# Attention with a bias and a mask: scores computed twice, by queries and by keys, with the maximum carried through DRAM

## The chip, the core and the metric

One core of a Trainium2 chip runs the whole program. The metric is the time of one launch on the device, in microseconds. The engines are TensorE (PE), VectorE (DVE), ScalarE (ACT), GpSimd (POOL) and SyncE (SP), which here only issues transfers.

## The reference

```python
# x, ctx: (8, 512, 256) fp32; 16 heads of 16; relative_bias (1, 16, 512, 512), shared by the batches
q = split_heads(layernorm(x) @ Wq.T + bq); k, v = split_heads(ctx @ Wk.T + bk), split_heads(ctx @ Wv.T + bv)
scores = q @ k.T / 4 + relative_bias
scores = where(key_padding_mask[:, None, None, :], scores, -inf)
x = x + tanh(g_xattn) * (softmax(scores) @ v -> (8, 512, 256)) @ Wo.T + bo    # bo inside the gate
p = layernorm(x) @ U1                    # 256 -> 64
x = x + tanh(g_ffn) * ((gelu(p @ V1 + b1) @ U2) @ V2 + b2)    # 64 -> 1024 -> 64 -> 256
```

There are 16 heads x 8 batches = 128 score matrices of 512 x 512, that is 512 tiles of 128 x 512. Projections and scores are held close to fp32 by splitting numbers into a high part and a rest.

## The kernel before, in words

Each engine has its own queue, written out by hand in five blocks, with semaphores between them; loops of the hardware (`turns`) repeat a body. Three stages follow each other.

*Projections*, over eight batches. TensorE turns weights and context by matmuls with an identity (`turn_weight`, `turn_tokens`), VectorE normalises x, and `by_tokens` (values) and `by_width` (keys, queries) do three fp32r matmuls for each product. Queries and keys are split into three bf16 parts and stored to DRAM (`qk_parts`). For each head `load_stacks` brings them back as stacks of 96 rows, with a row for the mask, so that one bf16 matmul of 97 rows gives a score tile.

*Attention*, in 128 slots (two heads x eight batches a turn, eight turns). For a slot `scores` makes four tiles with queries on the partitions; VectorE (`bias_scores`, L771) adds the bias from SBUF, stores the sum to `t_sb` and takes the maximum of each row in the same instruction; GpSimd (L458) and ScalarE (L589) subtract the maximum, two tiles each; TensorE turns the tiles by sixteen fp32 matmuls with the identity (`turn_scores`, L1018), so that keys are on the partitions; ScalarE takes exponentials (`exponentials`, L620), and `weigh` (L1031) multiplies by the values, four batches side by side in columns of 32. One more column of ones gives the sum of the exponentials. Four slots' output is turned (`read_values`), divided (`divide` on GpSimd), turned back (`turn_values`) and stored by SyncE. Scores run five slots ahead of `weigh`.

*Tail*: output projection, residual, second layer norm and feed-forward for each batch (`finish`). For each of eight f, `up` makes 128 rows, ScalarE the gelu, `down` (L1093) a matmul of 64 columns.

Within an engine the order is that of the text: an instruction that waits holds all that stand behind it.

Of the kernel before, what the change touches and what calls it, by code (L numbers as in the profile page):

```python
# [5 lines left out]
F32 = mybir.dt.float32  # L6
# [6 lines left out]
P = 128  # L13
# [6 lines left out]
TERMS = 6  # L20
ROWS = TERMS * DH
QUERY_PARTS = [(0, 3), (1, 2), (2, 1)]
KEY_PARTS = [(0, 3), (0, 2), (0, 1)]
# [4 lines left out]
GROUP = 4  # L28
VW = 32
SLOTS = 2 * B  # L30
TURNS = H // 2
GROUPS = SLOTS // GROUP
AHEAD_T = GROUP
AHEAD_S = AHEAD_T + 1
EARLY = 6
MROW = ROWS


PV_FREE = 1
T_FREE = 4  # L40
O_STORES = 16 * GROUP
WARM_UP = 14
WEIGHT_ORDER = (2, 1, 0, 3)
FF_BANKS = 3
STACKS = 16 * (len(QUERY_PARTS) + len(KEY_PARTS))
BATCH_LOADS = 16 * 2
# [3 lines left out]
def flamingo_kernel(nc, x, ctx_in, mask, g_xattn, g_ffn, rel_bias, Wq, bq, Wk, bk, Wv, bv, Wo, bo,  # L50
                    U1, V1, b1, U2, V2, b2, out, qk_parts, values):

    with ExitStack() as ctx:
# [8 lines left out]

        ident = sb("ident", [P, P])
        wT_h = sb("wT_h", [P, 4, J, D], F32R)
        wT_l = sb("wT_l", [P, 4, J, D], F32R)
# [14 lines left out]
        rstd = sb("rstd", [P, TT])  # L94


# [15 lines left out]

        v1_raw = y_out[:, 0].rearrange("p t d -> p (t d)")
        u1_raw = y_out[:, 1, 0, :].rearrange("p (j r) -> p j r", j=J)


        v_all = sb("v_all", [P, H, B * TT, DH])
        bias_sb = sb("bias_sb", [P, 2, TT, S])
        q_st = sb("q_st", [P, 2, B * S], BF16)
        k_st = sb("k_st", [P, 2, B * S], BF16)  # L120
        v_win = sb("v_win", [P, 2, B * TT, VW])
        o_sb = sb("o_sb", [P, 2, S])
        o_turned = sb("o_turned", [P, S // VW, VW])
        o_recip = sb("o_recip", [P, S // VW])
        mx = sb("mx", [P, 2, TT])
        mask_u8 = o_sb[:, :, :].rearrange("p u s -> p (u s)").bitcast(U8)


        with ExitStack() as phase:
            x_in = sb("x_in", [P, 2, TT, D], stack=phase)  # L130
            c_in = sb("c_in", [P, 2, TT, D], stack=phase)
            xT_h = sb("xT_h", [P, J, S], F32R, stack=phase)
            xT_l = sb("xT_l", [P, J, S], F32R, stack=phase)
            cT_h = sb("cT_h", [P, J, S], F32R, stack=phase)
            cT_l = sb("cT_l", [P, J, S], F32R, stack=phase)
            zf = sb("zf", [P, 2, J, S], stack=phase)
            parts = sb("parts", [P, 2, 2, 3 * J, S], BF16, stack=phase)
            w_raw = sb("w_raw", [P, 4, J, D], stack=phase)
        with ExitStack() as phase:
            p_sb = sb("p_sb", [P, 2 * GROUP, TT, S], stack=phase)  # L140
            t_sb = sb("t_sb", [P, 2, TT, S], stack=phase)

        passed_sp = sem("passed_sp")
        passed_dve = sem("passed_dve")
        ident_zero = sem("ident_zero")
        ident_done = sem("ident_done")
        win_zero = sem("win_zero")  # L150
        eps_done = sem("eps_done")
        weights_in = [sem(f"weights_in{w}") for w in range(4)]
        biases_in = sem("biases_in")
        consts_in = sem("consts_in")
        mask_in = sem("mask_in")
        bq_scaled = sem("bq_scaled")
# [4 lines left out]
        wt_done = sem("wt_done")  # L161
        wt_high = sem("wt_high")
        wt_low = sem("wt_low")
        ffn_high = sem("ffn_high")
        mask_done = sem("mask_done")
        mask_copied = sem("mask_copied")
# [7 lines left out]
        ctx_turned = sem("ctx_turned")  # L174
# [8 lines left out]
        qk_copied = [sem("q_copied"), sem("k_copied")]  # L183
        rest_done = [sem("q_rest"), sem("k_rest")]
        middle_done = [sem("q_middle"), sem("k_middle")]
        split_done = [sem("q_split"), sem("k_split")]
        parts_stored = [[sem(f"parts_stored{z}{u}") for u in range(2)] for z in range(2)]

        stack_early = sem("stack_early")
        stack_in = [sem(f"stack_in{u}") for u in range(2)]  # L190
        bias_in = [sem(f"bias_in{u}") for u in range(2)]
        scores_done = sem("scores_done")
        biased = sem("biased")
        lowered_pool = sem("lowered_pool")
        lowered_act = sem("lowered_act")
        turned = sem("turned")
        exp_done = sem("exp_done")
        v_window = sem("v_window")
# [7 lines left out]
        n_loaded = [sem(f"n_loaded{u}") for u in range(2)]  # L206
        n_high = sem("n_high")
# [26 lines left out]
        c_v = ctx_in.rearrange("b (t p) d -> b p t d", p=P)  # L234
        out_v = out.rearrange("b (t p) d -> b p t d", p=P)
        bias_v = rel_bias.rearrange("o h (t p) k -> (o h) p t k", p=P)
        parts_v = qk_parts.rearrange("z (j p) k s -> z p k j s", p=P)
        values_v = values.rearrange("b (j p) s -> b p j s", p=P)

        def turns(eng, n, body):  # L240

            with eng.Fori(0, n - 1) as i:
                body(i, False)
            body(n - 1, True)

        def turns_left(eng, n, body):

            with eng.Fori(0, n - 2) as i:
                body(i, 2)
            for left in (1, 0):  # L250
                body(n - 1 - left, left)
# [10 lines left out]
        def head_and_batch(s):  # L262

            return s % SLOTS // B, s % B

        block = ctx.enter_context(nc.Block())


        @block.sync
        def _(sp):  # L270
# [890 lines left out]
```

## Time and profile before

| | |
|---|---|
| median of three runs | 806.72 us (806.18 to 807.65) |
| the profiled execution | 808.95 us |
| its span, from first to last instruction | 807.1 us |
| mean granted clock of TensorE | 0.972 |
| busy: PE, DVE, ACT, POOL | 742.0, 566.6, 549.4, 406.1 us |
| moved by DMA | 82.78 MB |

The page of the profile gives busy time and share of each engine, the span in forty slices, the transfers, the chain of work that ended last and the costliest groups of instructions. A group's line names line, engine, operation, output and inputs, the count, the busy time and mean duration, and what ended the idle time before it. Matmuls overlap, so the distance between two starts tells more than the duration of one.

### The profile page before, as it was taken

The page shows a single profiled execution, that of the slowest core. Times are in us where ns is not written, and L with a number is a line of the kernel's source. Part 1 is how long each engine was busy: PE and PEld are TensorE (multiplying, and loading weights), DVE is VectorE, ACT ScalarE, POOL GpSimd, SP SyncE. Part 2 cuts the span into 40 slices and gives each one's busy share as a digit, 9 for nine tenths or more (in the row PEclk, how much of TensorE's full clock was granted, in tenths as well). Part 3 has the DMA queues.
Part 4 walks back from the last instruction along what each step waited for, and adds up shares of the span by engine and source line. Part 5 has one row for each costly group of instructions (what it writes and reads, how often), then busy time and mean ns, then how long its engine had stood idle before and what let it go on. Part 6 is the DMA issues. An engine that isn't in the chain of part 4 may idle for free.

```text
span 807.1 us, 16187 instructions
## 1 busy us (share of the span) xinstructions
PE 742.0 (92%) x4750; PEld 466.9 (58%) x4750; DVE 566.6 (70%) x1427; ACT 549.4 (68%) x722; POOL 406.1 (50%) x380
## 2 busy tenths in 40 slices
PE   6798967999899999999999899999999379999997
PEld 5677855566566556556565565566565245555552
DVE  4999958677677777687778678777776365655541
ACT  2486749688688788688788778878888034545433
POOL 2555635466455556456556556565654254343310
PEclk9999989999999999999999999999999779999999
DMA  5586382455163362451551633623620312222201
GB/s 189 165 260 223 122 260 96 89 138 121 25 143 86 58 142 71 74 130 24 133 119 30 138 88 56 144 78 65 143 40 11 108 59 79 78 78 78 78 27 52
DMA packets 54602, 82.78 MB, mean 103 GB/s; under 512 B 8626, under 2 KB 38866, under 8 KB 51667
## 3 DMA queue, kind: packets, MB, share of 16 engines
q1 hardware_dynamic: 46866, 74.89, 36.0%
q10 hardware_dynamic: 7680, 7.34, 3.0%
q14 instruction: 44, 0.35, 0.2%
q8 instruction: 12, 0.20, 0.1%
HBM read 61.22 MB, written 20.97 MB: 102 GB/s over the span
## 4 chain that ended last, share of the span: by engine, by line
PE 74%; DVE 9%; issue 6%; DMA 4%; ACT 2%; POOL 2%; SPq 1%; DVEq 0%; ACTq 0%; POOLq 0%
PE ps L1018 26%; PE ps L973 14%; PE ps L1031 13%; PE ps L1093 7%; PE ps L925 5%; PE ps L1086 5%; DVE zf L722 2%; DMA k_st<-qk_parts_dram 2%; DVE x_in L704 2%; PE ps L1126 2%; DVE t_sb L771 1%; PE ps L1076 1%; DVE stats L693 1%; DMA qk_parts_dram<-parts 1%; DVE v_all L729 1%
## 5 line engine op out<-in xcount | busy, mean ns | idle before, releaser
L771 DVE CUSTOM_DVE_ANT_0 t_sb<-ps,bias_sb 128x512 f32<-128x512 f32 x512 | 335.9, 685 | 130.0 <-PE ps L973 110.8
L458 POOL TENSOR_TENSOR t_sb<-mx,t_sb 128x512 f32<-128x512 f32 x256 | 261.2, 1042 | 201.5 <-DVE mx L771 201.5
L620 ACT ACTIVATE p_sb<-ps 128x1024 f32<-128x1024 f32 x256 | 258.9, 1012 | 26.0 <-PE ps L1018 26.0
L1018 PE MATMUL ps<-ident,t_sb 128*128 128x128 f32 x2048 | 273.5, 277 | 0.6 <-ACT t_sb L589 0.3
L1018 PEld LDWEIGHTS ps<-ident,t_sb 128*128 128x128 f32 x2048 | 240.5, 143 | 26.9 <-issue 11.4
L589 ACT ACTIVATE t_sb<-t_sb,mx 128x512 f32<-128x512 f32 x256 | 180.2, 716 | 77.4 <-DVE mx L771 77.4
L973 PE MATMUL ps<-k_st,q_st 97*128 97x512 bf16 x512 | 177.5, 387 | 22.9 <-DVE mx L771 14.1
L1031 PE MATMUL ps<-p_sb,v_win 128*32 128x512 f32 x1024 | 135.7, 604 | 0.5 <-ACT p_sb L620 0.5
L973 PEld LDWEIGHTS ps<-k_st,q_st 97*128 97x128 bf16 x512 | 49.7, 98 | 133.0 <-DVE mx L771 120.9
L673 ACT ACTIVATE hT<-ps,b_col 128x512 f32<-128x512 f32 x64 | 42.3, 687 | 47.1 <-PE ps L1086 47.0
L417 POOL TENSOR_TENSOR rstd<-mv,eps_pow 128x4 f32<-128x4 f32 x16 | 8.7, 546 | 102.4 <-DVE mv L698 102.4
L1093 PE MATMUL ps<-hT,u_sb 128*64 128x512 f32 x128 | 58.3, 614 | 0.0
L1031 PEld LDWEIGHTS ps<-p_sb,v_win 128*32 128x32 f32 x1024 | 20.6, 108 | 53.5 <-issue 41.9
L424 POOL TENSOR_TENSOR parts<-zf,parts 128x1024 bf16<-128x1024 f32 x14 | 33.9, 2435 | 18.5 <-ACT parts L530 18.5
L771 DVE DVE_READ_ACCUMULATOR2_ANT mx<- 128x1 f32 x512 | 42.3, 83 | 0.0
L1086 PEld LDWEIGHTS ps<-pT,v_h 128*128 128x128 f32 x64 | 12.0, 187 | 36.9 <-issue 32.5
L925 PE MATMUL ps<-wT_h,n_h 128*128 128x256 f32 x64 | 20.2, 315 | 14.2 <-DVE n_l L687 10.5
L704 DVE TENSOR_SCALAR xn<-x,mv,rstd 128x256 f32<-128x256 f32 x32 | 25.1, 841 | 11.3 <-POOL rstd L419 11.3
L1086 PE MATMUL ps<-pT,v_h 128*128 128x512 f32 x64 | 29.7, 464 | 2.8 <-DVE pT L687 2.8
L687 DVE TENSOR_TENSOR xnT_l<-ps,xnT_h 128x512 fp32r<-128x512 f32 x16 | 10.4, 687 | 29.5 <-ACT xnT_h L530 29.5
L704 DVE TENSOR_SCALAR x_in<-x_in,mv,rstd 128x256 f32<-128x256 f32 x32 | 29.9, 995 | 1.3 <-POOL rstd L419 1.3
L466 POOL TENSOR_TENSOR o_turned<-o_turned,o_recip 128x256 f32<-128x256 f32 x32 | 19.9, 622 | 21.8 <-DVE o_recip L816 21.8
(97 smaller groups left out, 836.0 us busy)
## 6 DMA issues: line engine op xcount, KB each, us to landing
bias_sb<-xattn_relative_bias_dram SPq DMA_DIRECT2D x16, 1024.0 KB, 6.1
qk_parts_dram<-parts SPq DMA_DIRECT2D x16, 768.0 KB, 4.2
q_st<-qk_parts_dram SPq DMA_DIRECT2D x15, 384.0 KB, 7.5
k_st<-qk_parts_dram SPq DMA_DIRECT2D x15, 384.0 KB, 9.6
x_in<-in_x_dram ACTq DMA_DIRECT2D x8, 512.0 KB, 4.6
values_dram<-o_sb SPq DMA_DIRECT2D x128, 32.0 KB, 1.6
n_in<-values_dram SPq DMA_DIRECT2D x8, 512.0 KB, 4.2
x<-in_x_dram SPq DMA_DIRECT2D x8, 512.0 KB, 5.2
```

What stands on the lines that cost most here:

```text
L458: ins = nc.gpsimd.tensor_tensor(t_sb[:, s % 2, t, :], mx[:, s % 2, t:t + 1].broadcast_to([P, S]), t_sb[:, s % 2, t, :], ALU.subtract)
L589: ins = nc.scalar.activation(t_sb[:, s % 2, t, :], t_sb[:, s % 2, t, :], ACT.Identity, bias=mx[:, s % 2, t:t + 1], scale=-1.0)
L620: nc.scalar.activation(p_sb[:, s % (2 * GROUP), 2 * p:2 * p + 2, :], ps[:, 2 + 2 * p:4 + 2 * p, :], ACT.Exp, scale=-1.0).then_inc(exp_done, 1)
L673: nc.scalar.activation(hT[:, f, :], ps[:, 4 + f % FF_BANKS, :], ACT.Gelu_apprx_tanh, bias=b1_col[:, f:f + 1]).then_inc(gelu_done, 1)
L704: ins = nc.vector.tensor_scalar(dst[:, t, :], src[:, t, :], mv[:, t, 0:1], rstd[:, t:t + 1], ALU.subtract, ALU.mult)
L771: nc.vector.tensor_tensor_reduce(out=t_sb[:, s % 2, t, :], in0=ps[:, t % 2, :], in1=bias_sb[:, u, t, :], scale=1.0, scalar=LOWEST, op0=ALU ...
L925: ins = nc.tensor.matmul(dst, a, b, start=(n == 0), stop=(n == len(terms) - 1))
L973: nc.tensor.matmul(ps[:, t % 2, :], q_st[0:MROW + 1, u, lo:lo + P], k_st[0:MROW + 1, u, b * S:(b + 1) * S], start=True, stop=True).then_in ...
L1018: ins = nc.tensor.transpose(ps[:, 2 + k, t * P:(t + 1) * P], t_sb[:, w, t, k * P:(k + 1) * P], ident[:, :])
L1031: ins = nc.tensor.matmul(ps[VW * g:VW * (g + 1), bank, :], v_win[:, h, (first + g) * TT + t, :], p_sb[:, (s - t + g) % (2 * GROUP), t, :], ...
L1086: ins = nc.tensor.matmul(ps[:, 4 + f % FF_BANKS, :], v1[:, f * P:(f + 1) * P], pT[:, :], start=(n == 0), stop=(n == 1))
L1093: return nc.tensor.matmul(ps[lo:lo + RANK, 7, :], u2_sb[:, f, :], hT[:, f, :], start=(f < 2), stop=(f >= FJ - 2))
```

## The change

Host side, before the launch: context, the four weights and a second copy of the bias (`bias_turned`) are laid out transposed. In the kernel:

- Queries and keys are split into two fp32r parts instead of three bf16 parts. Stacks have 49 rows (three products and the mask) and stand twice, at partitions 0 and 64, for a batch b and b + 4: two matmuls as row tiles. There are four stack buffers, each for half a head (a *step* e of 32: four batches).
- A *unit* is one tile of queries (or keys) of two batches; 256 units of two tiles, eight units a step. `scores(i)` and `bias_scores(i)` find the maxima only (the sums in `t_sb` are never read).
- The maxima of a step are subtracted inside the matmul, by rows of -1 in the key stack: `split_m` (GpSimd) splits them in two parts, `turn_m` (VectorE) turns them, `store_m` and `load_m` (SyncE) bring them through DRAM into two rows of `q_st`.
- `turned_scores(n)` computes the scores again with keys on the partitions, 51 rows: scores, mask, minus the maximum. Before it `add_bias(n)` puts the transposed bias into the same PSUM bank by matmuls of 96 rows with three stacked identities; the bias is split into three bf16 parts by GpSimd (`split_bias`) and restacked by `load_turn`.
- ScalarE's exponentials read the PSUM banks directly. Nothing is turned and nothing subtracted. ScalarE issues the stores of the output.
- All loops are written out. In the tail, `down_pair` issues the two matmuls of f and f + 1 one after the other.

The core of the diff, new lines, in the order of the file:

```diff
+SIDE = 64
+STEPS = 2 * H
+UNITS = 8 * STEPS
+PERIODS = UNITS // 2
+AHEAD = 14
+STACKS = 4
...
+            for e in range(STEPS):
+                h = e // 2
+                if e + 3 < STEPS:
+                    if e:
+                        sp.wait_ge(turned_done, 8 * e)
+                    load_stack(e + 3)
+                if e + 1 < STEPS:
+                    store_m(e + 1)
+                    load_m(e + 1)
+                if e % 2 == 0 and h + 1 < H:
+                    if h:
+                        sp.wait_ge(turned_done, 16 * h)
+                    load_turn(h + 1)
+                    if h + 2 < H:
+                        load_raw(h + 2)
+                        sp.wait_ge(biased, 32 * (h + 1))
+                        load_bias(h + 2)
...
+            split_m(0)
+            for e in range(STEPS):
+                h = e // 2
+                if e + 1 < STEPS:
+                    split_m(e + 1)
+                if e:
+                    divide(e - 1)
+                if h + 2 < H:
+                    split_bias(h + 2, e % 2)
+            divide(STEPS - 1)
...
+            for n in range(UNITS):
+                exponentials(n)
+                if n % 8 == 7 and n >= 15:
+                    store_values(n // 8 - 1)
...
+            for w in range(PERIODS + 1):
+                for i in (2 * w + AHEAD, 2 * w + AHEAD + 1):
+                    if i < UNITS:
+                        bias_scores(i)
+                    if i % 8 == 6 and 8 <= i - 6 < UNITS + 8 and i >= 16 and i // 8 - 1 < STEPS:
+                        turn_m(i // 8 - 1)
+                if w >= 4 and w % 4 == 0:
+                    read_values(w // 4 - 1)
+                    invert_sums(w // 4 - 1)
+                if w >= 5 and w % 4 == 1:
+                    turn_values(w // 4 - 1)
...
+            def turned_scores(n):
+                e, kt, pair = n // 8, n % 8 // 2, n % 2
+                u = e % STACKS
+                if n % 8 == 0:
+                    pe.wait_ge(m_in[e % 2], M_LOADS * (e // 2 + 1))
...
+            for w in range(PERIODS):
+                if 2 * w + AHEAD < UNITS:
+                    scores(2 * w + AHEAD)
+                turned_scores(2 * w)
+                add_bias(2 * w + 1)
+                turned_scores(2 * w + 1)
+                if 2 * w + AHEAD + 1 < UNITS:
+                    scores(2 * w + AHEAD + 1)
+                if w:
+                    weigh(w - 1)
+                if w + 1 < PERIODS:
+                    add_bias(2 * w + 2)
```

`store_m(e)` waits for `turn_m(e)`, which waits for `split_m(e)`; `load_m(e)` waits for the landing of `store_m(e)` and is two transfers; `load_turn(h)` waits for both halves of `split_bias(h)` and is four transfers; `load_stack` is eight. `split_bias(h, 0)` waits for `load_raw(h)` and is eight operations on 128 x 512; `turn_values(e)` waits for `divide(e)`, and `divide(e)` for `read_values(e)` and `invert_sums(e)`.

## Rows read from the trace of the kernel before

**Rows 1.** The page, busy time and share of the span and instructions of each engine.
```profile
PE 742.0 (92%) x4750; PEld 466.9 (58%) x4750; DVE 566.6 (70%) x1427; ACT 549.4 (68%) x722; POOL 406.1 (50%) x380
```

**Rows 2.** Busy time by stage: stretch, length, each engine's us, clock, DMA share, GB/s.
```profile
0.00:142.00 142.00, 113.92 (x654) 93.46 (x654) 113.92 (x199) 88.83 (x124) 72.65 (x57) 0.96 0.60 187
142.00:628.00 486.00, 472.75 (x3472) 288.44 (x3472) 362.43 (x1071) 389.45 (x493) 276.01 (x289) 0.99 0.40 89
628.00:656.00 28.00, 11.27 (x53) 10.83 (x54) 14.57 (x22) 2.25 (x3) 12.31 (x7) 0.63 0.22 75
656.00:807.00 151.00, 144.04 (x573) 74.14 (x571) 75.67 (x136) 68.91 (x103) 45.12 (x28) 1.00 0.22 71
```

**Rows 3.** Timeline of TensorE in one slot: start, us, line, operation, count.
```profile
301.25 0.60 PE L973 MATMUL ps<-k_st,q_st 97*128 97x512 bf16 x2
301.78 1.07 PE L1031 MATMUL ps<-p_sb,v_win 128*32 128x512 f32 x8
302.78 0.39 PE L973 MATMUL ps<-k_st,q_st 97*128 97x512 bf16 x1
...
305.06 0.60 PE L973 MATMUL ps<-k_st,q_st 97*128 97x512 bf16 x2
```

**Rows 4.** Timeline of TensorE, two fp32r matmuls of the projections.
```profile
93.58 0.39 PE L925 MATMUL ps<-cT_h,wT_h 128*128 128x512 f32 x1
93.81 0.39 PE L925 MATMUL ps<-cT_l,wT_h 128*128 128x512 f32 x1
```

**Rows 5.** Timeline of VectorE, two tiles of biased scores in a row.
```profile
301.82 0.69 DVE L771 CUSTOM_DVE_ANT_0 t_sb<-ps,bias_sb 128x512 f32<-128x512 f32 x1 [0.69 <-PE ps L973]
302.44 0.08 DVE L771 DVE_READ_ACCUMULATOR2_ANT mx<- 128x1 f32 x1
302.44 0.69 DVE L771 CUSTOM_DVE_ANT_0 t_sb<-ps,bias_sb 128x512 f32<-128x512 f32 x1
```

**Rows 6.** Transfers by form: issuing queue, count, KB each, median us to landing.
```profile
values_dram<-o_sb SPq DMA_DIRECT2D x128, 32.0 KB, 1.6
q_st<-q_st SPq DMA_DIRECT2D x1, 8.0 KB, 4.4
```

**Rows 7.** Timeline of SyncE's queue, the issue of three stack loads.
```profile
161.36 2.08 SPq L283 DMA_DIRECT2D q_st<-qk_parts_dram  x3
```

**Rows 8.** Timeline of TensorE at the start of attention, with the idle time before.
```profile
114.19 1.01 PE L973 MATMUL ps<-k_st,q_st 97*128 97x512 bf16 x2 [5.19 <-DMA k_st<-qk_parts_dram]
```

**Rows 9.** Stretches with the granted clock (third number from the end).
```profile
118.00:120.00 2.00, 2.00 (x6) 1.61 (x5) 1.59 (x5) 0.86 (x2) 0.00 (x0) 0.52 1.00 355
120.00:122.00 2.00, 1.72 (x10) 0.92 (x9) 1.76 (x4) 1.76 (x4) 0.13 (x1) 1.00 0.01 3
646.00:654.00 8.00, 4.39 (x19) 4.16 (x20) 6.32 (x12) 0.37 (x1) 5.81 (x6) 0.50 0.00 0
```

**Rows 10.** Stretches while stacks and bias are loaded: the last number is GB/s.
```profile
164.00:166.00 2.00, 2.00 (x17) 1.03 (x14) 1.78 (x5) 1.59 (x3) 1.31 (x2) 1.00 1.22 383
170.00:172.00 2.00, 2.00 (x19) 1.02 (x17) 1.59 (x8) 1.89 (x3) 1.07 (x2) 1.00 1.05 176
```

**Rows 11.** Groups by line and form: count, busy us, mean ns, idle before.
```profile
L458 POOL TENSOR_TENSOR t_sb<-mx,t_sb 128x512 f32<-128x512 f32 x256 | 261.2, 1042 | 201.5 <-DVE mx L771 201.5
L424 POOL TENSOR_TENSOR parts<-zf,parts 128x1024 bf16<-128x1024 f32 x14 | 33.9, 2435 | 18.5 <-ACT parts L530 18.5
L453 POOL COPY v_win<-v_all 128x512 f32 x14 | 8.6, 613 | 0.0
L466 POOL TENSOR_TENSOR o_turned<-o_turned,o_recip 128x256 f32<-128x256 f32 x32 | 19.9, 622 | 21.8 <-DVE o_recip L816 21.8
L812 DVE STREAM_TRANSPOSE o_turned<-ps 128x512 f32<-128x512 f32 x32 | 22.7, 711 | 1.5 <-PE ps L1031 1.5
```

**Rows 12.** Timeline of TensorE: last values of attention, and the feed-forward.
```profile
624.01 3.64 PE L1031 MATMUL ps<-p_sb,v_win 128*32 128x512 f32 x32 [0.30 <-ACT p_sb L620]
...
717.00 1.07 PE L1093 MATMUL ps<-hT,u_sb 128*64 128x512 f32 x2
...
718.67 1.07 PE L1093 MATMUL ps<-hT,u_sb 128*64 128x512 f32 x2
```

More of the change, by code:

```diff
@@ L122, in flamingo_kernel @@
+        turn_1 = sb("turn_1", [96, TT, TT * S], BF16)
+        p_sb = sb("p_sb", [P, RING, 2, S])
         o_sb = sb("o_sb", [P, 2, S])
         o_turned = sb("o_turned", [P, S // VW, VW])
[L124 to L138, printed above, removed]
@@ L466, in divide @@
+            def divide(e):
+                pool.wait_ge(recip_done, e + 1)
                 nc.gpsimd.tensor_tensor(o_turned[:, :, 0:DH], o_turned[:, :, 0:DH],
@@ L1051, in attend @@
-            def attend(i, last):
-                for s in range(SLOTS - GROUP if last else SLOTS):
-                    more = not (last and s + AHEAD_S >= SLOTS)
-                    if more:
-                        scores(i, s + AHEAD_S, 0)
-                        scores(i, s + AHEAD_S, 1)
-                    weigh(i, s)
-                    if more:
-                        scores(i, s + AHEAD_S, 2)
-                    turn_scores(i, s + AHEAD_T, 0)
-                    if more:
-                        scores(i, s + AHEAD_S, 3)
-                    for k in range(1, TT):
-                        turn_scores(i, s + AHEAD_T, k)
@@ new lines, in _, with scores @@
+            pe.wait_ge(w_low, 1)
+            project_values(0)
+            turn_tokens(0)
+            pe.wait_ge(w_low, 3)
+            for i in range(B):
+                project_keys(i)
+                project_queries(i)
+                if i + 1 < B:
+                    turn_tokens(i + 1)
+                    project_values(i + 1)
+            def scores(i):
+                e, qt, pair = i // 8, i % 8 // 2, i % 2
+                u = e % STACKS
+                if i % 8 == 0:
+                    pe.wait_ge(stack_in[u], STACK_LOADS * (e // STACKS + 1))
+                if i:
+                    pe.wait_ge(biased, 2 * i - 1)
+                for s in range(2):
+                    at = SIDE * s
+                    nc.tensor.matmul(ps[:, (2 * i + s) % S_BANKS, :], q_st[at:at + ROWS_S, u, pair, qt * P:(qt + 1) * P],
+                                     k_st[at:at + ROWS_S, u, pair, :], start=True, stop=True).then_inc(scores_done, 1)
@@ new lines, in add_bias @@
+            def add_bias(n):
+                h, kt = n // 16, n % 8 // 2
+                if n % 16 == 0:
+                    pe.wait_ge(turn_in[h % 2], TURN_LOADS * (h // 2 + 1))
+                if n >= 2:
+                    pe.wait_ge(exp_done, n - 1)
+                for s in range(2):
+                    for c in range(TT):
+                        nc.tensor.matmul(ps[VW * c:VW * (c + 1), T_BANK + 2 * (n % 2) + s, :], ident_3[:, :],
+                                         turn[h % 2][:, c, kt * S:(kt + 1) * S], start=True, stop=False)
@@ new lines, in weigh @@
+            def weigh(w):
+                e, kt = w // 4, w % 4
+                h = e // 2
+                pe.wait_ge(exp_done, 2 * w + 2)
+                if kt == 0 and e:
+                    pe.wait_ge(o_read, e)
+                for g in range(4):
+                    pair, s = g // 2, g % 2
+                    b = pair_batches(e, pair)[s]
+                    ins = nc.tensor.matmul(ps[VW * g:VW * g + VC, O_BANK, :], v_all[:, h, TT * b + kt, :],
+                                           p_sb[:, (2 * w + pair) % RING, s, :], start=(kt == 0), stop=(kt == TT - 1))
+                ins.then_inc(pv_done, 1)
```

1216 lines of the change are left out of this document (565 added, 651 removed).

## The prediction

> **What bounds the kernel now.** I read the page's busy shares first [rows 1], then the busy time by stage [rows 2], then the timeline of TensorE in one attention slot [rows 3]. The reader should see three stages: projections to about 142 us, attention from 142 to 628, the tail with the feed-forward from 628 to 807. In attention TensorE is busy 473 of 486 us at full clock, VectorE 362, ScalarE 389, GpSimd 276 [rows 2]. One slot (one head of one batch, four 128x512 score tiles) starts at 301.25 and the next at 305.06: 3.81 us, with TensorE never idle inside it [rows 3]. So attention is bound by TensorE, and the sixteen fp32 turnings of a slot are what is large in it: after scores and values take 0.5 and 1.0 us, the other 2.3 us are turnings with two score matmuls between them.
>
> **What the change takes away.** The turnings of scores (2048), the subtraction of the maximum (256 each on ScalarE and GpSimd), the turnings of weights and context. If nothing else limited it, what would attention cost? A period w of the new loop does the work of one slot: four score tiles by queries, four by keys, sixteen bf16 matmuls that put the bias into PSUM, four value matmuls.
> - An fp32r matmul of 512 columns starts 0.23 us after the one before [rows 4]. Row tiles side by side appear in no row. Bounds: two for one, 0.23, or one after the other, 0.46. Four column tiles do run side by side: the eight value matmuls (two passes of four) take 1.0 us, where one alone lasts about 0.6 [rows 3]. I take 0.23 a pair: 4 pairs, 0.9 us. By the Trainium skill (TensorEngine Tiling, Key Properties) different tiles run in parallel, of which no trace here shows the row kind; by that page this term is 0.9, by tiles in turn 1.8.
> - Sixteen bias matmuls, four at a time, one pass each: 4 x 0.23 = 0.9. Values 0.9.
> - A change of shape costs about 0.1: scores follow values 1.0 us after their start, where two passes of 0.43 are 0.86 [rows 3]. Five of them, 0.6.
>
> Sum 3.3 us a period (3.2 to 4.2, the upper end with row tiles in turn). VectorE needs less: 0.62 us from one tile's start to the next [rows 5], 2.5 a period, plus, once in four periods, two transposes of 0.71 and a reciprocal. Four periods make a step e (half a head, eight units): 13.3 us, against 15.2 for four slots now. That would be the whole gain, and it is not what I expect.
>
> **The wait that the change adds, in each of 32 steps.** The maxima now travel: `turn_m(e)` on VectorE, `store_m(e)` to DRAM, `load_m(e)` back as two rows of `q_st`, and only then may `turned_scores(8e)` run. Where does each stand in its queue? VectorE does `turn_m(e)` after `bias_scores(8e+14)` (index i = 8k+6, k = e+1). TensorE does `scores(8e+14)` immediately before `turned_scores(8e)`, both at w = 4e. So the fourteen units of lead are used up: the round trip begins only when TensorE has nothing ahead of the waiting matmul. Behind it on TensorE stand `scores(8e+15)`, the bias matmuls and `weigh`; so VectorE and ScalarE stand too. Its price, by the nearest transfers [rows 6]: a 32 KB store lands in 1.6 us, a copy into one row of `q_st` in 4.4. Store 2.0, SyncE's pick-up 0.1, first load's issue 0.6 (three stack issues take 2.08) [rows 7], second issue and landing 3.3: 6.0 us; bounds 3.9 (both at 1.6) and 9.7 (both at 4.4). I lean to the lower row for the store, which has 128 rows over many DMA engines, and between the rows for the load. The Trainium skill (DMA: Bandwidth & Descriptors, Why a DMA increments its semaphore by 16 and not by 1) lets a copy whose slowest dimension is 2 use two engines; that speaks for a slow load and no run here shows it.
>
> A cycle, from one `store_m` to the next, is then 6.0, TensorE from `turned_scores(8e)` to `scores(8e+22)` 4 x 3.3 + 0.2, landing of the last tiles and two of VectorE's 1.9, `turn_m` 0.2: 21.5 us. TensorE idles some 7 us in it. What follows idle time is in the trace: after a wait of 5.19 us that ended at 114.2 the granted clock was 0.50 until about 119 and 1.00 from 120 [rows 8, 9]. Five us at the lower level (1.2 GHz) do half the work: +2.5. **24 us** a plain cycle.
>
> **A second wait, in fourteen of the odd steps.** For even e = 2h, SyncE issues `load_raw(h+2)` after `load_m(e+1)` and `load_turn(h+1)`. GpSimd's queue has `split_bias(h+2, 0)`, which waits for that load, ahead of `split_m(e+2)` and `divide(e)`. VectorE's `turn_values(e)` at w = 4e+5 waits for that `divide`, with `bias_scores(8e+26)` and all later units behind it. So from `store_m(e+1)`: two loads of m issued 3.3; then 1.57 MB of bias thirds and 1.05 MB raw at about 300 GB/s (2 us windows show 383 to 176) [rows 10] 8.7, landing 1.0: 13.0 (11 to 18.5). GpSimd's eight operations: four copies at 0.61, four subtractions at 1.04 to 1.22 (half of 2435 ns), 0.1 of waiting each: 7.8 [rows 11]. `split_m` and `divide` 1.2, `turn_values` 0.7 [rows 11]: VectorE is free at 22.7. TensorE has waited by then, and from `scores(8e+27)` to `scores(8e+30)` needs 5.5, with half clock 8; last tiles and `turn_m` 1.6. **32 us** for such a cycle (26 to 42). The steps for h = 14 and 15 have no such load.
>
> **Stages around it.** Projections: no turnings of context and weights, but the split parts are now two fp32 parts instead of three bf16. The traffic to the first step is 16.8 MB of parts, 8.4 of x and context, 1.1 of weights, 4.2 of biases, 1.6 of thirds, 3.1 of stacks: 35.2 MB. Now the stage moves 187 GB/s at a DMA share of 0.60 [rows 2], so some 310 at full share: 113 us. VectorE's work is no longer than that by my count. Then the last store (5), eight stack issues (5), landing (3), ten units of scores and bias work (about 10 with the start of the stage): the first `store_m` near 140 us, where attention's steady part starts now too. Bounds 125 to 160.
>
> The tail: from the last exponential at about 625 [rows 12] to 807 is 182 us. The start of it (batch 0's path to the first gelu) keeps its length: its stores and loads stand behind the last exponential as now. New in it is `down_pair`: two 64-column tiles one after the other. Now one f takes 1.67 us (717.00 to 718.67) [rows 12], two 3.33. After: four fp32r matmuls 0.93, the pair side by side 0.86, two changes of shape 0.24, half a us of waiting for the second gelu: 2.5. Saved 0.8 x 3.5 a batch, 23 us for eight (0 to 27): 159.
>
> Last two steps: no scores are left (units end at 256), `turn_m(31)` is at once, 27 us together.
>
> **Sum.** 140 + 14 x 32 + 16 x 24 + 27 + 159 = 1158; around the span lie 1.85 us (808.95 against 807.1), so 1160 us. The profiled execution stands 0.3% above the median of 806.72, which is far below my errors.
>
> **The rivals.**
> 1. The load of raw bias is hidden: all thirty cycles are plain. For it: SyncE could have it landed sooner, GpSimd has time over. Against it: its place behind `load_m(e+1)` is fixed by the order. 140 + 30 x 24 + 27 + 159 + 2 = 1048 us. Chance 0.17.
> 2. TensorE is slower than I take it: row tiles run in turn (period 4.2, cycles 27.5 and 34, 1240 us with the rest as above), or the clock never comes back after the waits (period 6.5, cycles 34 and 35, 1370 us). For it: at 646 to 654 us waits and work in turn left the clock at 0.50 [rows 9]. Against: the work between waits is 14 us long here, and 5 us brought it back. Chance 0.18.
> 3. The other side: the maxima's round trip is covered by work, as fourteen units ahead suggest, and the raw load too; then cycles are TensorE's 13.6 us: 140 + 30 x 13.6 + 27 + 159 + 2 = 736 us, faster. The point from which it decides: the kernel is faster if a mean cycle is below (806.7 - 328) / 30 = 16.0 us, and TensorE's 13.6 leave 2.4 us for the round trip, less than two landings at 1.6. For it: nothing but the lead in units. Chance 0.03.
> 4. The change doesn't do what it says (VectorE or GpSimd slower on the new forms so that they set the period): 1250 to 1350. Chance 0.02.
>
> **How the numbers follow.** Forecast 0.60, rivals 0.17, 0.18, 0.03, 0.02. Range: from 1015 (rival 1 with a short round trip) to 1320 (rival 2 in the middle); outside lie the rest of rival 2, rival 3 and an extreme of the bounds. A measurement of this kernel can tell 0.2% from no change. Faster by more than that 0.03, within it 0.01, slower 0.96.
>
> **What the profile after would show.** TensorE waiting 32 times or nearly for a DMA into `q_st`, 6 to 9 us each time or more; VectorE's `turn_values` waiting for GpSimd some 14 times; GpSimd waiting for the DMA into `raw_t`; steps of attention alternating long and short; granted clock below 0.9 in attention; the feed-forward at about 16 us a batch. I am wrong if TensorE has no wait on the m rows, or if cycles are alike; wrong in size if the round trip is 4 or 9 us instead of 6.

## The result, and the profile after

The changed kernel takes **1273.58 us** in the median (1264.83 to 1276.23, 4 runs) against 807.18 us (806.18 to 812.63, 4 runs) for the kernel before on the same chip: a ratio of 1.5738, 95% interval 1.5631 to 1.5844. The forecast was 1160 us with a range of 1015 to 1320. The profiled execution took 1264.83 us, its span is 1262.9 us; numbers below are from it. Its mean granted clock is 0.727.

First the page: busy time and share of each engine, the granted clock in forty slices (in tenths).

```profile
PE 842.3 (67%) x5182; PEld 339.2 (27%) x5182; DVE 572.6 (45%) x1467; ACT 360.5 (29%) x409; POOL 350.2 (28%) x431
PEclk8797756867666666676757566666666577889999
```

TensorE was busy 92% of 807 us before [rows 1] and is busy 67% of 1263 us now. It issues only 432 matmuls more, but its busy time is 100 us longer, since the clock stands at 0.5 to 0.7 through attention. No engine is the bound any more.

The stages, from windows as in [rows 2] (stretch, length, busy time of the five engines, clock, DMA share, GB/s):

```profile
0.00:167.00 167.00, 100.39 (x484) 81.01 (x484) 106.08 (x198) 31.95 (x46) 77.54 (x81) 0.80 0.66 211
167.00:1094.00 927.00, 611.01 (x4076) 176.88 (x4076) 376.47 (x1113) 259.49 (x256) 218.96 (x317) 0.67 0.34 88
1094.00:1130.00 36.00, 18.27 (x84) 13.90 (x84) 20.81 (x34) 10.92 (x15) 12.56 (x9) 0.76 0.32 100
1130.00:1263.00 133.00, 112.59 (x541) 67.44 (x540) 69.22 (x125) 58.15 (x93) 41.15 (x25) 1.00 0.23 72
```

Attention was 486 us and is 927: nearly all of the loss. What did the engines wait for in it? The view of waits (engine, operation, what released it: us in total, times, longest):

```profile
POOL parts_t L442 <- DMA raw_t<-in_bias_turned_dram: 414.1, 14, 30.8
PE ps L927 <- DMA q_st<-m_rows_dram: 176.7, 30, 6.3
DVE o_sb L749 <- POOL o_turned L465: 148.8, 16, 11.7
PE ps L906 <- DVE mx L725: 145.4, 26, 11.3
```

TensorE stands 30 times, 5.9 us each, for the maxima that come back through DRAM. It stands another 145 us for VectorE, which stands for GpSimd, which stands 14 times for the raw bias: the two waits of the prediction. The starts of `store_m` on SyncE's queue measure the cycles (start, us of issuing, line). Here are a long one, 671.58 to 708.91, and a plain one, 708.91 to 732.99:

```profile
671.58 0.34 SPq L291 DMA_DIRECT2D m_rows_dram<-m_turned  x1
673.02 1.35 SPq L298 DMA_DIRECT2D q_st<-m_rows_dram  x2
674.47 4.66 SPq L274 DMA_DIRECT2D turn<-parts_t  x4
679.18 1.99 SPq L269 DMA_DIRECT2D raw_t<-in_bias_turned_dram  x1
...
708.91 0.34 SPq L291 DMA_DIRECT2D m_rows_dram<-m_turned  x1
...
732.99 0.34 SPq L291 DMA_DIRECT2D m_rows_dram<-m_turned  x1
```

Most cycles are within 0.2 us of 37.3 and 24.1 in turn. The long one is closed by GpSimd, whose timeline is:

```profile
688.40 1.17 POOL L442 CAST parts_t<-raw_t 128x512 bf16<-128x512 f32 x2 [29.95 <-DMA raw_t<-in_bias_turned_dram]
...
695.07 0.20 POOL L459 CAST m_parts<-mx 128x16 fp32r<-128x16 f32 x1
...
695.53 0.62 POOL L465 TENSOR_TENSOR o_turned<-o_turned,o_recip 128x256 f32<-128x256 f32 x1
```

and by VectorE behind it, whose `turn_values` ends a wait of 9.97 us and whose `turn_m` follows 12.5 us later:

```profile
696.18 0.71 DVE L749 STREAM_TRANSPOSE o_sb<-o_turned 128x512 f32<-128x512 f32 x1 [9.97 <-POOL o_turned L465]
708.68 0.21 DVE L733 STREAM_TRANSPOSE m_turned<-m_parts 128x32 f32<-128x32 f32 x1
```

TensorE in both (its two pauses of 8.85 and 5.86 us, then one period at the lower clock and one at the full):

```profile
697.54 0.80 PE L906 MATMUL ps<-k_st,q_st 49*128 49x512 f32 x2 [8.85 <-DVE mx L725]
...
713.27 0.80 PE L927 MATMUL ps<-q_st,k_st 51*128 51x512 f32 x2 [5.86 <-DMA q_st<-m_rows_dram]
...
718.81 0.79 PE L906 MATMUL ps<-k_st,q_st 49*128 49x512 f32 x2
719.41 0.63 PE L927 MATMUL ps<-q_st,k_st 51*128 51x512 f32 x2
...
724.38 0.50 PE L906 MATMUL ps<-k_st,q_st 49*128 49x512 f32 x2
724.72 0.40 PE L927 MATMUL ps<-q_st,k_st 51*128 51x512 f32 x2
725.05 0.61 PE L917 MATMUL ps<-turn,ident 96*32 96x512 bf16 x8
...
726.27 1.05 PE L940 MATMUL ps<-p_sb,v_all 128*17 128x512 f32 x8
...
727.69 0.50 PE L906 MATMUL ps<-k_st,q_st 49*128 49x512 f32 x2
```

The clock (third number from the end) over the same stretch:

```profile
710.00:712.00 2.00, 0.00 (x0) 0.00 (x0) 0.00 (x0) 0.00 (x0) 0.00 (x0) 0.56 0.01 1
...
722.00:724.00 2.00, 2.00 (x14) 0.50 (x16) 1.80 (x5) 0.80 (x1) 0.00 (x0) 0.52 0.00 0
724.00:726.00 2.00, 2.00 (x25) 0.72 (x16) 1.21 (x4) 0.84 (x1) 0.00 (x0) 1.00 0.03 8
```

A period is 3.31 us at full clock (724.38 to 727.69) and about 5.6 at half. Of the 19.5 us between the return of the maxima and the next `turn_m`, the first 10.5 run at half clock.

### The profile page after: what moved, and what is told of

It reads as the page before. It is cut to its first block, busy times and chain, and to the rows that moved or that the text cites. A ratio compares the mean times of both kernels' runs of the same rounds, so it can differ in the third digit from the quotient of the medians.

```text
span 1262.9 us, 14519 instructions
## 1 busy us (share of the span) xinstructions
PE 842.3 (67%) x5182; PEld 339.2 (27%) x5182; DVE 572.6 (45%) x1467; ACT 360.5 (29%) x409; POOL 350.2 (28%) x431
## 4 chain that ended last, share of the span: by engine, by line
PE 45%; DMA 21%; SPq 10%; POOL 8%; DVE 6%; issue 6%; ACT 3%; ACTq 0%; DVEq 0%
PE ps L940 11%; DMA raw_t<-in_bias_turned_dram 10%; PE ps L917 10%; PE ps L906 7%; PE ps L927 7%; SPq L274 6%; DMA x_in<-in_x_dram 4%; PE ps L839 4%; DMA m_rows_dram<-m_turned 3%; DMA q_st<-m_rows_dram 3%; PE ps L996 3%; POOL raw_t L445 2%; SPq L298 2%; ACT hT L622 2%; PE ps L990 2%
## 5 line engine op out<-in xcount | busy, mean ns | idle before, releaser
L725 DVE CUSTOM_DVE_ANT_0 t_sb<-ps,bias_q 128x512 f32<-128x512 f32 x512 | 332.9, 688 | 371.5 <-PE ps L906 366.0
L927 PE MATMUL ps<-q_st,k_st 51*128 51x512 f32 x512 | 155.3, 603 | 176.7 <-DMA q_st<-m_rows_dram 176.7
L906 PE MATMUL ps<-k_st,q_st 49*128 49x512 f32 x512 | 152.3, 591 | 149.6 <-DVE mx L725 145.4
L917 PE MATMUL ps<-turn,ident 96*32 96x512 bf16 x2048 | 210.5, 495 | 0.0
L940 PE MATMUL ps<-p_sb,v_all 128*17 128x512 f32 x1024 | 198.8, 861 | 0.1
L442 POOL CAST parts_t<-raw_t 128x512 bf16<-128x512 f32 x64 | 37.9, 621 | 414.1 <-DMA raw_t<-in_bias_turned_dram 414.1
L927 PEld LDWEIGHTS ps<-q_st,k_st 51*128 51x128 f32 x512 | 63.2, 244 | 269.9 <-DMA q_st<-m_rows_dram 186.1
L906 PEld LDWEIGHTS ps<-k_st,q_st 49*128 49x128 f32 x512 | 64.3, 248 | 234.8 <-DVE mx L725 174.7
L445 POOL TENSOR_TENSOR raw_t<-raw_t,parts_t 128x512 f32<-128x512 f32 x64 | 73.1, 1163 | 0.0
L451 POOL TENSOR_TENSOR parts_t<-raw_t,parts_t 128x512 bf16<-128x512 f32 x64 | 72.8, 1159 | 0.0
L448 POOL CAST parts_t<-raw_t 128x512 bf16<-128x512 f32 x64 | 37.4, 614 | 0.0
```

Of the source, the lines that this page charges most:

```text
L445: nc.gpsimd.tensor_tensor(raw_t[:, t], raw_t[:, t], parts_t[:, 0, t], ALU.subtract).then_inc(part_done, 1)
L451: nc.gpsimd.tensor_tensor(parts_t[:, 2, t], raw_t[:, t], parts_t[:, 1, t], ALU.subtract).then_inc(part_done, 1)
L725: nc.vector.tensor_tensor_reduce(out=t_sb[:, s, :], in0=ps[:, j % S_BANKS, :], in1=bias_q[:, h % 2, qt, :], scale=1.0, scalar=LOWEST, op0= ...
L906: nc.tensor.matmul(ps[:, (2 * i + s) % S_BANKS, :], q_st[at:at + ROWS_S, u, pair, qt * P:(qt + 1) * P], k_st[at:at + ROWS_S, u, pair, :], ...
L917: nc.tensor.matmul(ps[VW * c:VW * (c + 1), T_BANK + 2 * (n % 2) + s, :], ident_3[:, :], turn[h % 2][:, c, kt * S:(kt + 1) * S], start=True ...
L927: ins = nc.tensor.matmul(ps[:, T_BANK + 2 * (n % 2) + s, :], k_st[at:at + ROWS_T, u, pair, kt * P:(kt + 1) * P], q_st[at:at + ROWS_T, u, p ...
```

## The experiments

The same table for all. "Cycles" are the distances between starts of `store_m` that most pairs of steps show. Where a range stands behind the time, there were several runs; the other experiments are one run each.

| run | time, us | cycles, us | clock |
|---|---|---|---|
| before | 807.18 | | 0.972 |
| after | 1273.58 | 37.3 / 24.1 | 0.727 |
| e1 raw bias early | 1180.16 | 30.9 / 23.7 | 0.786 |
| e2 maxima turned early | 1024.72 | 28.6 / 15.1 | 0.831 |
| e3 both | 979.07 (974.99 to 982.9) | 24.0 / 17.0 | 0.828 |
| e4 64 matmuls in the wait | 1267.62 | 37.4 / 24.0 | 0.768 |
| e5 both bias loads early | 1075.38 | 24.1 / 23.3 | 0.801 |
| e6 e5 and e2 | 963.97 | 19.6 / 21.2 | 0.835 |
| e7 112 matmuls in the wait | 1200.54 | 34.9 / 19.7 | 0.867 |
| e8 row tiles on the same rows | 1426.06 | 26 to 41 | 0.673 |
| e9 x on ScalarE's queue | 1250.84 | 37.4 / 24.1 | 0.720 |
| e10 all of it early | 870.04 (867.18 to 875.17) | 21 to 23 / 14 | 0.883 |
| e11 four loads of maxima | 894.53 | 15 to 22 | 0.872 |
| e12 sixteen units ahead | 977.03 (974.98 to 981.16) | 26.5 / 16 | 0.837 |

**e1: the raw bias is loaded by ScalarE's queue, ahead of its time.**

```diff
-                        load_raw(h + 2)                      # SyncE, behind load_m and load_turn
+            def load_raw(h):                                 # ScalarE, after exponentials(16h - 33)
+                act.wait_ge(part_done, 16 * h)
+                act.dma_start(raw_t[:, :, :], bias_tv[h]).then_inc(raw_in, 16)
```

> The load of the raw bias is issued from ScalarE's queue as soon as GpSimd has done with the last one, instead of behind the two loads of the maxima on SyncE; all else as in the changed kernel. My theory (two waits, of which the long steps' one is this load's place in the queue): the 14 long cycles of 37.3 us become plain ones of 24.1, 14 x 13.2 = 185 us less, about 1080 us, GpSimd no longer waits some 30 us for raw_t. Rival (the long steps are long because a head's 5 MB and GpSimd's sixteen operations take that long, wherever the load is issued): above 1200 us.

The long cycles shrank from 37.3 to 30.9 us, not to 24. GpSimd's wait has another name now:

```profile
POOL parts_t L441 <- DMA turn<-parts_t: 337.0, 14, 25.9
```

`split_bias(h+2, 0)` writes `parts_t`, of which there is one, and `load_turn(h+1)` still reads from it. Two things stood ahead of GpSimd in the same place of SyncE's queue, and taking away one shows the other. My rival 1 had named only the first.

**e5: both loads early**, with e1's edit and

```diff
                 if e:
                     sp.wait_ge(turned_done, 8 * e)
+                if e % 2 == 0 and h + 1 < H:
+                    load_turn(h + 1)                         # ahead of store_m(e + 1)
```

> Raw bias from ScalarE's queue as in the first run, and load_turn(h+1) too is taken in front of store_m(e+1) on SyncE (the stack load behind it in even steps); turn_m stays where the change has it. The first run left cycles of 30.8 us in which GpSimd waits for turn<-parts_t, because parts_t has one buffer that load_turn(h+1) must have read before split_bias(h+2, 0). My theory now: the second wait is the place of both loads in SyncE's order. All cycles become plain, 24 us: 1264 - 14 x 13.2 = about 1080 us. Rival (transfers and GpSimd's work of a head are simply too much): long cycles stay near 31, 1180 us.

1075.38 us, with all cycles between 21.5 and 24.8. GpSimd still waits 14 times for `turn<-parts_t`, but 22.8 us in all instead of the 337.0 of e1: this is what rival 1 described. The second wait costs about 14 x 13 us, of 198 gained.

**e2: the maxima are turned three units sooner**, with the bias loads as they were.

```diff
-                    if i % 8 == 6 and 8 <= i - 6 < UNITS + 8 and i >= 16 and i // 8 - 1 < STEPS:
+                    if i % 8 == 3 and i >= 19 and i // 8 - 1 < STEPS:
```

> turn_m(e) stands three units earlier in VectorE's queue (after bias_scores(8e+11) instead of 8e+14), nothing else. My theory: plain cycles lose the 4.4 us round trip and most of the half clock behind it and come to 14 to 16 us; the long ones keep the wait for raw_t and GpSimd (25 us to VectorE's release), so a head takes about 45 us instead of 61.4: about 1020 us. Rival (the clock stays at its lower level because the tiles use little of the array, not because of the waits): plain cycles about 20 us, 1100 us or more.

Both kinds of cycle lose 9 us, more than the 5.9 us of the wait. The lead of fourteen units was there, and the place of `turn_m` in VectorE's order threw it away. Wait and lower clock behind it (4.4 us, by e7 below) make 10.3 together, and nine of them go.

**e3: e1 and e2 together.**

> Both edits of the first two together. My theory: neither wait is left, cycles are TensorE's four periods of 3.3 plus little, 14 us; 167 + 30 x 14 + 27 + 172 = about 790 us, with the granted clock above 0.95 in attention. Rival (low clock by itself): period 5.6 to 6, cycles 23, about 1060 us. Rival (row tiles, DMA traffic or SyncE's issues become the bound once the waits are gone): cycles 17 to 20, 880 to 970 us.

Ratio to before 1.2159 (1.2082 to 1.2236). Of the miss of 190 us I first blamed `parts_t` for all, as GpSimd waits 255.1 us for it in 14 times. But e6, which takes that wait away as well, is only 15 us shorter: something stood right behind it.

**e4 and e7: is it the wait or the clock after it?** TensorE repeats `add_bias` ahead of the `turned_scores` that waits, 8 times in e4, 14 in e7; each repetition starts the bank anew.

```diff
                 if 2 * w + AHEAD < UNITS:
                     scores(2 * w + AHEAD)
+                if w % 4 == 0 and w:
+                    for _ in range(8):                       # 14 in e7
+                        add_bias(2 * w + 1, True)
                 turned_scores(2 * w)
```

> The changed kernel, with the bias matmuls of the next unit issued eight more times (64 bf16 matmuls, 4.4 us at full clock; their result is overwritten) in front of each matmul that waits for the maxima, so that TensorE is busy in the round trip. My theory (the wait lowers the clock, and the low clock then costs some 5 us a cycle): after the round trip the clock is 1.00, plain cycles come from 24.1 to about 19, long ones change little since GpSimd sets them; 16 x 5 = 80 us less, about 1185 us. Rival (the half clock costs nothing, as other engines set the pace after the wait, or it comes from something else): 1264 us or more.

Nothing was gained, as 1267.62 us lies within the 1264.83 to 1276.23 of the kernel without them: 3.64 us of matmuls filled the wait but for its last 2.27 us, and the clock fell all the same. TensorE and the clock in e4:

```profile
706.38 3.64 PE L917 MATMUL ps<-turn,ident 96*32 96x512 bf16 x64
712.29 0.62 PE L927 MATMUL ps<-q_st,k_st 51*128 51x512 f32 x2 [2.27 <-DMA q_st<-m_rows_dram]
```

```profile
712.00:714.00 2.00, 1.71 (x12) 0.52 (x14) 0.00 (x0) 1.02 (x1) 0.00 (x0) 0.63 0.67 193
720.00:722.00 2.00, 2.00 (x12) 0.60 (x16) 0.97 (x3) 1.02 (x1) 0.00 (x0) 0.50 0.00 0
```

> The changed kernel with fourteen instead of eight repeated bias matmul groups (112 matmuls, 6.4 us) ahead of the wait for the maxima. With eight, 2.3 us of waiting was left and the clock fell to 0.50 as before, 0.4 us after the work resumed. My theory: with the wait filled the clock stays 1.00, plain cycles come to 24.1 - 5 = 19 us and the half of the long ones after it doesn't shorten them: about 1185 us. Rival (the lower clock isn't caused by the wait): still 0.50 for some 10 us in each cycle, about 1270 us.

With 6.23 us of matmuls the plain cycle fell from 24.1 to 19.7 us, though TensorE can go on no sooner than before:

```profile
560.14 6.23 PE L917 MATMUL ps<-turn,ident 96*32 96x512 bf16 x112
566.30 0.50 PE L927 MATMUL ps<-q_st,k_st 51*128 51x512 f32 x2
```

The granted clock is 1.00 in every stretch of two us from 566 to 590. So the lower clock after the wait costs 4.4 us a plain cycle. The prediction had 2.5. The long cycles fell too, by 2.4 us, and the whole time to 1200.54, where I had 1185.

**e8: do row tiles run side by side?** Both batches' score matmuls read the rows of the first, so the second batch's scores are those of the first.

```diff
                 for s in range(2):
-                    at = SIDE * s
+                    at = 0
```

> The changed kernel, but both matmuls of a score pair read partitions 0 to 48 or 50, so that they are no longer different row tiles; the second batch's scores are then those of the first (its part of the output is another computation). If row tiles ran side by side, each of four pairs a period now costs more: at full clock two of 0.23 us for one pair, period 3.3 to about 3.8 to 4.2; a plain cycle 24.1 to 27 or 28, long ones 37.3 to 39: 16 x 3.5 + 14 x 2 = 85 us more, about 1350 us. If they ran in turn already, the time stays at 1265.

1426.06 us. A pair that took 0.60 us at half clock (718.81 to 719.41 above) takes 1.02:

```profile
606.99 1.22 PE L906 MATMUL ps<-k_st,q_st 49*128 49x512 f32 x2
608.01 1.05 PE L927 MATMUL ps<-q_st,k_st 51*128 51x512 f32 x2
```

So the row tiles do run together, as the Trainium skill says of different tiles (TensorEngine Tiling, Key Properties); 0.42 us is one matmul at half clock. At full clock the second of a pair would have cost 0.22 (0.56 in place of 0.34). I expected less than was lost because most of the cycle runs at half clock here, where the price is double.

**e6: e5 and e2 together.**

> As the run before, and turn_m three units earlier. My theory: neither wait is left; cycles of 15 us in both kinds of step, from 979 us (17 and 24) down by 14 x 9 + 14 x 2: about 825 us. Rival (SyncE's issues, 14 us a step pair for stacks, thirds and bias, are then late for the stacks): cycles of 17 to 20, 870 to 950 us.

963.97 us, far from the 825 expected, with e5's wait and e2's both dealt with. TensorE still waits 28 times for the maxima, 75.4 us in all. What is left is a third thing: `load_m` now flies while the thirds of the bias and the raw bias do. In quiet it takes 2.9 us from its issue to the matmul (710.36 to 713.27 after); here 568.24 to 576.05, 7.8 us. TensorE also waits 16 times for the key stacks, 28.4 us (1.0 in the kernel after, 4.3 in e3), as e5's order puts half of their loads later: part of what the rival of this run said. The transfers beside that slow `load_m`:

```profile
570.00:572.00 2.00, 0.44 (x4) 0.13 (x2) 1.31 (x4) 0.00 (x0) 0.00 (x0) 1.00 0.84 280
572.00:574.00 2.00, 0.00 (x0) 0.00 (x0) 0.00 (x0) 0.00 (x0) 0.00 (x0) 1.00 1.00 343
```

**e9: the prologue.** ScalarE's queue issues the loads of x, which stood behind the stores of the parts.

```diff
-                    load_x(i + 2)                            # SyncE
+                if i + 3 < B:
+                    load_x(i + 3)                            # ScalarE, after x_parts(i + 1)
```

> One edit to the changed kernel: the loads of x in the prologue are issued by ScalarE's queue behind its own waits, and no longer stand on SyncE's queue behind the stores of the projected parts. Everything from the first store of the maxima on is left as it is. Theory (the prologue came out 27 us longer than the forecast's 140 us because each x load waited some 7 us behind a store on SyncE): the first store of the maxima starts 15 to 20 us sooner, at 148 to 153 us instead of 167.5, and the time falls by the same, to about 1247 us. Rival (the prologue is bound by the 211 GB/s that it moves, and the x loads merely showed up as the last to land): the first store stays within 5 us of 167.5 and the time within 1260 to 1270 us.

The first `store_m` starts at 146.76 us instead of 167.53, and the stretch before it moves 240 GB/s instead of 211. The order of the queue was the bound and not the bytes. The run is 14 us shorter than the profiled one of the kernel after, in which three cycles came out 7 us shorter together, and 23 us shorter than the median.

**e10: everything early**, `turn_m` five units sooner.

```diff
-                    if i % 8 == 3 and i >= 19 and i // 8 - 1 < STEPS:
+                    if i % 8 == 1 and i >= 17 and i // 8 - 1 < STEPS:
```

> Everything of the earlier edits together: raw bias loads on ScalarE's queue, the load of the turned bias issued ahead of the store of the maxima, the x loads on ScalarE's queue, and the turning of the maxima five units before its old place instead of three. Theory (a cycle is the round trip of the maxima plus the stretch from the scores that use them to the next turning, so two more units of 2.8 to 3.3 us leave the cycle): cycles of 15 to 17 us in place of 19.6 and 21.2, 32 steps less some 4.5 us each, and some 15 us less of prologue: 810 to 870 us, level with the kernel before or a little above it. Rival (at that spacing TensorE's own work at the granted clock sets the cycle: 8 units of 2.2 to 2.8 us at a mixed clock are 18 to 22 us): cycles stay at 19 to 21 us and the time at 930 to 960 us, the prologue's gain alone.

870.04 us, ratio to before 1.0801 (1.0774 to 1.0827): the best of the new scheme. Most of the cycles that have no bias transfer beside the round trip are at 13.4 to 15 us, so TensorE's 13.3 us is reached and the round trip hidden. Twelve are at 20 to 24. One of these, SyncE's queue and TensorE:

```profile
500.62 0.34 SPq L291 DMA_DIRECT2D m_rows_dram<-m_turned  x1
506.27 1.35 SPq L298 DMA_DIRECT2D q_st<-m_rows_dram  x2
507.72 4.02 SPq L274 DMA_DIRECT2D turn<-parts_t  x4
```

```profile
513.57 0.80 PE L939 MATMUL ps<-q_st,k_st 51*128 51x512 f32 x2 [4.38 <-DMA q_st<-m_rows_dram]
```

Store 5.65 us and loads 7.3, 12.95 together, where the quiet round trip is 4.36.

**e11: e10 with four loads of one row each** instead of two of two rows.

```diff
-                    sp.dma_start(q_st[at:at + 2, ...], src).then_inc(m_in[e % 2], 16)
+                    for r in range(2):
+                        sp.dma_start(q_st[at + r:at + r + 1, ...], src[r:r + 1]).then_inc(m_in[e % 2], 16)
```

> The kernel with everything early, with one more edit: the two loads that bring a step's maxima back as rows of the query stack become four, one row of the stack each. Theory (each small load is carried by few of the 16 DMA engines and queues there behind the transfers of the raw and turned bias, 7 us instead of 2.2 from issue to landing): four smaller ones spread over more engines and land in 4 to 5 us under load, worth 1 to 2 us a cycle, 30 to 60 us less than the run with two loads. Rival (the landing time is the queueing of whatever is behind the bias transfers, however many loads there are, and each issue costs SyncE 0.6 us or more): no gain, or 1 to 2 us a cycle more.

894.53 us, 24 more than e10. The waits for the maxima did become shorter (51.6 us in 15 instead of 67.8 in 14), but issuing takes 2.80 us instead of 1.35 and everything behind it on SyncE's queue is later: TensorE's waits for the key stacks grew from 11.5 to 28.7 us. The two changes about cancel, so where the 24 us come from is not shown. The rule that the outermost dimension sets how many engines carry a transfer, two for these loads (the Trainium skill, DMA: Bandwidth & Descriptors, Why a DMA increments its semaphore by 16 and not by 1), can't be told from these times, since no row names the engines. But few engines alone don't explain the delay, as the store of the maxima, with 128 rows, also went from 1.4 to 5.65 us.

**e12: sixteen units ahead**, the maxima turned one unit sooner than in e10, the key half of each stack on ScalarE's queue, and `load_turn` behind `load_m` again. The main lines against e10:

```diff
-AHEAD = 14
+AHEAD = 16
...
-                if e % 2 == 0 and h + 1 < H:
-                    load_turn(h + 1)
-                elif e + 3 < STEPS:
-                    load_stack(e + 3)
+                if e + 3 < STEPS:
+                    load_stack(e + 3, 2)                     # the queries' four transfers
                 if e + 1 < STEPS:
                     store_m(e + 1)
                     load_m(e + 1)
+                if e % 2 == 0 and h + 1 < H:
+                    load_turn(h + 1)
```

> The kernel with everything early, and three more edits that lengthen the way between the maxima and their use and shorten the queue on it: scores by queries run 16 units ahead of those by keys instead of 14, the maxima are turned one unit sooner (so with the first unit of the next step), and of each step's eight stack loads the four of the keys go to ScalarE's queue while SyncE issues the four of the queries ahead of the store of the maxima and the load of the turned bias behind the load of the maxima. Theory (what is left over the 13.2 us that four full-clock periods of 3.3 us take is waiting for the maxima and the stacks): the wait goes from nearly all steps, cycles are 13.5 to 15 us, and the time is 151 + 32 x 14 + 13 + 173, about 785 us (760 to 810), level with or a little below the kernel before. Rival (more work between the landings only means more transfers beside them: store and loads of the maxima take 5 and 7 us instead of 2.4 and 2.2, and the loads on ScalarE hold up exponentials): cycles of 16 to 18 us, 830 to 880 us.

977.03 us, ratio 1.2092 (1.2033 to 1.215), neither theory. To lighten the round trip I had moved `load_turn` back to where e1 found it a bound. The waits:

```profile
POOL parts_t L438 <- DMA turn<-parts_t: 226.1, 14, 16.9
DVE m_turned L755 <- POOL m_parts L457: 153.2, 15, 12.7
```

GpSimd's `split_bias` waits for `parts_t`, `split_m` stands behind it on the same queue, and now the maxima themselves are late. ScalarE's exponentials stand 9.32 us before 435.14, while it issues the four key loads and four stores of output. The deeper lead had no chance to show anything. Four things were changed at once, so what each costs is not shown; whether the lead helps alone was not tried.

## Why the prediction was right in direction and low in size

**The stages of the sum**, each against its measured value:

| term | predicted | measured |
|---|---|---|
| start to first `store_m` | 140 | 167.5 |
| thirty cycles | 14 x 32 + 16 x 24 = 832 | 895.4 (167.53 to 1062.88) |
| last two steps | 27 | 28 (to 1091) |
| tail | 159 | 172 |
| span | 1158 | 1262.9 |

**The mechanism held.** A wait for the m rows in 30 of 32 steps, GpSimd's wait for the raw load in 14, `turn_values` behind `divide`, long and short steps in turn: each was named with its place. e2 and e5 remove one of the two each, and the cycles fall where they should. Rival 3, the only way to a faster kernel, failed for the reason given, as the round trip starts when no work is ahead.

**The plain cycle, 24 predicted and 24.1 measured, is right by luck, by two errors that cancel.** The round trip was 4.36 us, not 6.0. The nearest row for the load, 4.4 us for a copy within the stack [rows 6], was far too dear for one from DRAM that took 2.9 with its second issue. In the other direction, the clock stayed low for 10.5 us of work and not 5 [rows 8, 9], which costs 5.2 us by the count and 4.4 by e7 against 2.5 in the sum. The period, 3.3 us, came out at 3.31. Its parts are a little different: pairs 0.34 each with the change of shape in them, eight bias matmuls 0.55, values 0.87.

**The long cycle, 32 predicted and 37.3 measured, is the first term that was mis-sized.** From `store_m` to the landing of the raw bias I had 13.0 us and it took 16.8 (671.58 to 688.40). I priced 1.57 MB of thirds by bandwidth and their four issues at nothing; they hold SyncE from 674.47 to 679.18, and the raw load is issued behind them and lands 9.2 us later. GpSimd's eight operations took 6.7 us to `split_m` (7.8 predicted). Then `turn_m` came 12.5 us after the start of `turn_values`, where I had 10. After its pause of 8.85 us TensorE runs at half clock through the whole of this part, 697.54 to 706.91.

**The prologue, 27 us too short, is the second.** I took bytes at full DMA share. The share was 0.66. The chain that ended last shows what held it (start, us, what):

```profile
63.26 7.06 DMA x_in<-in_x_dram
70.34 1.42 DVE stats L638 x4
...
72.16 1.30 DVE parts L668 x2
73.48 0.59 SPq L335
...
74.11 0.91 SPq L258
...
75.07 6.64 DMA x_in<-in_x_dram
```

VectorE ends the parts of a batch (L668); their store (L335) and the context's load (L258) stand ahead of `load_x` in SyncE's order, so the x of a later batch is asked for only then and lands 7 us later. e9 took this away and gained 20.8 us there; the other 7 of the 27 stay open. I had argued about volume where the chain of waits asks for order.

**The tail, 13 us too short, is the third.** I saved 2.8 us a batch; the batch got 17.6 us long (1158.51 to 1176.11), 1.1 less than 18.7 before. The new side was right: a pair of f takes 2.52 us where I had 2.5.

```profile
1158.51 0.39 PE L990 MATMUL ps<-pT,v_h 128*128 128x512 f32 x1
...
1160.50 1.08 PE L996 MATMUL ps<-hT,u_sb 128*64 128x512 f32 x4 [0.43 <-ACT hT L622]
...
1163.02 1.08 PE L996 MATMUL ps<-hT,u_sb 128*64 128x512 f32 x4 [0.31 <-ACT hT L622]
```

The old side was wrong. I took 3.33 us for each of four pairs from one place [rows 12], but the kernel before ends a batch with the downs of three f in one go. This is its timeline of TensorE:

```profile
706.64 1.93 PE L1093 MATMUL ps<-hT,u_sb 128*64 128x512 f32 x6
```

So its eight f take 11.7 us (a batch's 18.7 before the next start at 715.51 is 696.8, and the downs end at 708.5) and not 13.3; the new ones take 10.6.

**Rival 1 was mis-priced.** It said 1048 us if the raw load is hidden. Hiding it gives 1180 (e1); one more buffer had to come free, and with that 1075 (e5). **Rival 2's second half** (the clock never comes back) is half true: it comes back 10.5 us after the wait, in time for the last third of a plain cycle, and in e8 only after some 14 us (628.84 to 643).

**What is left open.** e10's mean cycle is 17.4 us ((672.8 - 151.7) / 30, by the starts of `store_m`). With its other stages as they are, 352 us, it would have to be 15.1 to meet the kernel before. The twelve cycles that are some 7 us longer than the rest are more than that difference, by arithmetic and not by a run. Moving the bias transfers away from the round trip without holding up `parts_t` (a second buffer for it, or a split of the transfers over both steps) was not tried.

## What to carry to other kernels

A lead counted in units is worth only what is left of it at the instruction that starts the round trip: find that instruction in its engine's own order, and ask what the reader of the result has ahead of it then. A load placed "after" in a queue of transfers is behind the issue time of all ahead of it, and what waits for it may wait for a second buffer as well, so before pricing "this wait goes", list everything that its engine needs at that instruction. And a short wait of TensorE can cost more than its length: price the work behind it at the lower clock, and don't fill the wait by half.

## What the runs showed that I had not expected

- A pause of 2.27 us in e4, after 3.64 us of dense matmuls, is followed by the same ten us at 0.50 (1.2 GHz) as one of 5.86 us. After a wait of only 1.00 us in e3 (to 562.75) the clock was 0.62 and 0.53 in the stretches from 564 to 568, and 1.00 after. But a wait of 1.07 us in e7 (to 587.17), behind 6.23 us of dense matmuls, left it at 1.00 in all stretches from 586 to 594: a short wait doesn't always bring the clock down. A pause of 5.60 us in e6 (to 576.05) left it at 1.00 up to 574 and at 0.51 only after that, so the loss falls on the work that follows.
- How long the lower clock lasts differs as well. In e6 it was back at 1.00 some 5 us after that pause (0.78 in the stretch from 580 to 582, 1.00 from 582), in the kernel after and in e4 only after ten. Why is open, and the 4.4 us of e7 hold for that kernel's plain cycles.
- Small transfers slow down beside large ones: 16 KB of maxima stored in 1.4 us in quiet and 5.65 in e10, two loads of 8 KB in 2.9 and 7.3 to 7.8. In the last two thirds of such a load 280 to 350 GB/s moved; beside the store it was 185 down to 50 GB/s (500 to 506), behind a load of 1 MB issued at 494.75.
- The time to issue a transfer is not fixed. The load of raw bias takes SyncE 1.99 us to issue at 679.18, one of the same 1 MB for the bias by queries 0.43 at 531.00 in e10; four key loads took ScalarE 1.78 us at 410.45 and 6.33 at 424.80 in e12. Both long ones stand right behind other large transfers. An engine that also computes stands still for that time.
